# GpSimd's scales for four tiles at once, a ring of eight hidden tiles, and two positions more of lag

## The chip, the cores and the metric

The kernel runs on one core of a Trainium2 chip. The metric is the device time of one execution in microseconds, as a median over several runs. Each engine (TensorE, VectorE, ScalarE, GpSimd, and SyncE for most transfers) works through its own instructions in order; what one engine needs of another it waits for with a semaphore.

## The reference, cut to what matters

The program is four layers on 2048 rows of 256 values: a feed-forward layer with low-rank experts, a quantized mixture of experts, a feed-forward layer with gates, and a filter in frequency space. The change is in the second:

```python
def bitlinear(x, w):
    xn = rmsnorm(x, BIT_EPS)
    xq = activation_quant(xn)      # one scale per row: 127 / max(|xn|), rounded
    wq = weight_quant(w)           # one scale per matrix, values -1, 0, 1
    return xq @ wq.T

def bit_mlp(x, gate_proj_w, down_proj_w):
    gate, y = jnp.split(bitlinear(x, gate_proj_w), 2, axis=-1)
    return bitlinear(jax.nn.silu(gate) * y, down_proj_w)     # hidden: 512 values a row

shared_out = bit_mlp(x_flat, shared_gate_w, shared_down_w)   # all 2048 rows
# softmax router, the best 2 of 8 experts, at most 320 rows for each
for e in range(8):
    routed += w_keep[:, None] * bit_mlp(x_flat, expert_gate_w[e], expert_down_w[e])
```

For each row of the hidden values two numbers are needed before the down product: the mean square and the largest magnitude. From them come the factor with which the row is rounded to whole numbers, and the factor by which the down product is multiplied afterwards. GpSimd computes these.

## The kernel before

**Tiles.** A tile is 128 rows. The shared MLP has 16, the experts have 20 (8 times 320 rows, gathered by expert; every fifth tile, `t % 5 == 2`, holds rows of two experts and is called split: its products are done twice on half-filled operands). `SEQ` is the order of these 36 tiles: 12 shared, 20 expert, 4 shared. Each engine has a loop over positions `g` and does in a position what its loop body says, for tiles at different distances behind `g`. Nothing else sets the order.

**One tile's way**, with the distance in positions behind `g` at which each step stands in its engine's loop:

- TensorE, `turn_rows(g+1)` (L644): transposes the rows of tile g+1 in position g.
- VectorE, `rows_turned(g+2)` (L1435, for a split tile L1432 and L1433): copies them out of PSUM; it is the first thing in VectorE's position g.
- TensorE, `gate_up(g)` (L656): eight or four matmuls into two of four banks.
- ScalarE, `silu(g)` (L1008), VectorE, `hidden(g)` (L1442): gate times up into `hf[:, g % NB]`, then the largest magnitude (L1445).
- ScalarE, `square(g-1)` (L1014): the sum of squares.
- GpSimd, `hidden_scales(k)` (L1813 to L1828): eight small operations for two tiles at once, each waiting for the one before. Two are powers (L1815, L1821). The seventh (L1826) is the factor for rounding, the eighth (L1828) the factor for the output.
- VectorE, `hidden_round(g-3)` (L1449): rounds `hf` in place; it stands last in VectorE's position, behind `hidden`.
- TensorE, `turn_hidden(g-5)` (L664): four transposes of `hf` into the one bank `HT`; they wait for the rounding (`hr`) and for the copy before (`h_tc`).
- ScalarE, `hidden_turned(g-5)` (L1027, split L1023 and L1024): copies them out as `h_t`.
- TensorE, `mlp_down(g-6)` (L673): the down product into the one bank `DN`.
- VectorE or ScalarE, `out_of(g-6)`: for shared tiles L1459, for even expert tiles L1462, both on VectorE ahead of `hidden`; for odd expert tiles L1034 on ScalarE.

`hf` and the small buffer `mst` are rings of `NB = 6` tiles. The matmuls are issued in program order, so what stands in TensorE's loop behind a waiting instruction waits with it.

**Beside it.** GpSimd gathers the rows of the expert tiles (L1790), some ahead of each `hidden_scales`, as `GATHERS` says. `tile_scales` (L1800) makes the factors of five expert tiles once their gathers have landed, as `SCALES` says. In VectorE's positions 4 to 6 the shared weights of one more expert are made ternary, a third each (`w_tern`: two L1176 and two L1182). Weights of the next stage are loaded as 8 pieces, each split into two parts: ScalarE's `s_high` (L996) and VectorE's `s_low` (L1422), in the positions that `PIECES` names, `s_low` as the last thing of VectorE's position. SyncE's loads of the following weights (`types`, L438) wait for the last two `s_low`.

**Behind it.** When the last expert output (position 31's tile) is stored, GpSimd gathers the results by token (L1848), VectorE combines them (L1486, L1488), TensorE transposes them (L697) and the next stage starts (L715), with ScalarE's casts into `x_hi` (L1058). The four shared tiles behind the experts, positions 32 to 35, fall beside these gathers.

Of the kernel before, what the change touches and what calls it, by code (L numbers as in the profile page):

```python
# [9 lines left out]
BF16 = mybir.dt.bfloat16  # L10
F16 = mybir.dt.float16
U32 = mybir.dt.uint32
ALU = mybir.AluOpType
# [5 lines left out]
P = 128  # L19
# [3 lines left out]
KD, KF = D // P, F // P  # L23
PR = 2 * S
NP = N // PR
TP = PR // P
# [18 lines left out]
W2C = 3 * R + D  # L45
ROUND = 1.5 * 2.0 ** 23
DUMP = NS
NB = 6


def need(eng, sem, value):

    if not (isinstance(value, int) and value <= 0):
        eng.wait_ge(sem, value)
# [8 lines left out]
def _program(nc, a, ctx):  # L63
# [14 lines left out]
    keep = Area(base)  # L78
    xs = keep.put("xs", [P, NT, D], F32)
    w_odd = Area(base).put("w_odd", [P, GW + DW], F32)  # L80
    x_hi = keep.put("x_hi", [P, KD, PR], F32R)
    x_lo = keep.put("x_lo", [P, KD, PR], F32R)
    id_f = keep.put("id_f", [P, P], F32)
# [94 lines left out]
    g_sb = r3.put("g_sb", [P, 2, I], F32)  # L178
    hf = r3.put("hf", [P, NB, I], F32)
    h_t = r3.put("h_t", [P, 2, KI, P], BF16)  # L180
    h_ta = r3.put("h_ta", [P, KI, P], BF16)
    h_tb = r3.put("h_tb", [P, KI, P], BF16)
    mst = r3.put("mst", [P, 10, NB], F32)
    m_junk = r3.put("m_junk", [P, I], BF16)
    inv = r3.put("inv", [P, ST], U32)
    ms_s = r3.put("ms_s", [P, NT], F32)
    ms_e = r3.put("ms_e", [P, ST], F32)
    top = Area(nc.sbuf_usable_end // 32 * 32 - 2 * 4096)
# [80 lines left out]
    UP = 2 * R + D  # L269


    LATE = NT - TP
    SEQ = [("shared", t) for t in range(LATE)] + [("expert", t) for t in range(ST)] + [("shared", t) for t in range(LATE, NT)]
    G = len(SEQ)
    AT = {tile: g for g, tile in enumerate(SEQ)}
    PIECES = {AT["expert", 2 * n + 7]: n for n in range(6)}
    PIECES.update({AT["expert", ST - 1] + 7 + n: 6 + n for n in range(2)})
    GATHERS = (5, 3, 2, 2, 2, 1, 1, 1, 1, 2)
    SCALES = {3: 0, 5: 1, 8: 2, 11: 3}
    LAST_Y = AT["expert", ST - 1] + 1  # L280

    def is_split(g):
        kind, t = SEQ[g]
# [2 lines left out]
    def on_act(g):  # L286
        kind, t = SEQ[g]
        return kind == "expert" and t % 2 == 1
# [167 lines left out]
    def _(pe):  # L456
# [203 lines left out]
        def turn_hidden(g):  # L660
            pe.wait_ge(q.hr, g + 1)
            need(pe, q.h_tc, g)
            for k in range(KI):
                last = nc.tensor.transpose(bank[HT][:, k * P:(k + 1) * P], hf[:, g % NB, k * P:(k + 1) * P], id_f[:, :])  # L664
            last.then_inc(q.h_tp, 1)

        def mlp_down(g):
            pe.wait_ge(q.h_tc, g + 1)
            need(pe, q.y_ok, g)
            seq = [(m, w, k) for m, w in weights(g) for k in range(KI)]  # L670
            for n, (m, w, k) in enumerate(seq):
                lhs = h_t[:, g % 2, k, :] if m is None else (h_ta, h_tb)[m][:, k, :]
                last = mm(bank[DN][:, 0:D], lhs, w[:, GW + k * D:GW + (k + 1) * D], start=n == 0, stop=n == len(seq) - 1)  # L673
            last.then_inc(q.dn, 1)
# [3 lines left out]
        pe.wait_ge(q.built2, 4)  # L678
        turn_rows(0)
        turn_rows(1)  # L680
        for g in range(G + 6):
            if 1 <= g < G - 1:
                turn_rows(g + 1)
            if g < G:
                gate_up(g)
            if 0 <= g - 5 < G:
                turn_hidden(g - 5)
            if 0 <= g - 6 < G:
                mlp_down(g - 6)

        def turn_x(p):
            need(pe, q.f_ok, 2 * (p - 1))
# [160 lines left out]
    def _(act):  # L853
# [155 lines left out]

        def square(g):  # L1010
            act.wait_ge(q.hmul, g + 1)
            need(act, q.mch, 8 * ((g - NB) // 2 + 1))
            need(act, q.hsq, g)
            fn(m_junk[:, :], hf[:, g % NB, :], ACT.Square, accum_out=mst[:, 0, g % NB:g % NB + 1]).then_inc(q.hsq, 1)  # L1014

# [13 lines left out]
        def out_of(g):  # L1029
            t = SEQ[g][1]  # L1030
            act.wait_ge(q.dn, g + 1)
            act.wait_ge(q.mch, 8 * (g // 2) + 8)
            need(act, y_out[t % TE], 16 * (t // TE))
            fn(ys[:, t % TE, :], bank[DN][:, 0:D], ACT.Copy, scale=mst[:, 8, g % NB:g % NB + 1]).then_inc(q.y_ok, 1)  # L1034

        for g in range(G + 6):
            if g < G:
                silu(g)
            if g in PIECES:
                if PIECES[g] == 6:  # L1040
                    for k in range(TE):
                        act.wait_ge(y_out[k], 16 * (E // 2))
                s_high(PIECES[g] // 2, PIECES[g] % 2)
            if 0 <= g - 1 < G:
                square(g - 1)
            if 0 <= g - 6 < G and on_act(g - 6):
                out_of(g - 6)
            if 0 <= g - 5 < G:
                hidden_turned(g - 5)

# [98 lines left out]
    def _(v):  # L1151
# [285 lines left out]
        def hidden(g):  # L1437
            kind, t = SEQ[g]
            scale = ms_s[:, t:t + 1] if kind == "shared" else ms_e[:, t:t + 1]
            v.wait_ge(q.silu, g + 1)  # L1440
            need(v, q.h_tp, g - NB + 1)
            stt(hf[:, g % NB, :], bank[YB[g % 2]][:, :], scale, g_sb[:, g % 2, :], ALU.mult, ALU.mult).then_inc(q.hmul, 1)  # L1442
            v.wait_ge(q.hmul, g + 1)
            need(v, q.mch, 8 * ((g - NB) // 2 + 1))
            red(mst[:, 1, g % NB:g % NB + 1], hf[:, g % NB, :], X, ALU.max, apply_absolute_value=True).then_inc(q.hmax, 1)  # L1445

        def hidden_round(g):
            v.wait_ge(q.mch, 8 * (g // 2) + 7)
            ts(hf[:, g % NB, :], hf[:, g % NB, :], mst[:, 7, g % NB:g % NB + 1], ROUND, ALU.mult, ALU.add).then_inc(q.hr, 1)  # L1449

        def out_of(g):
            kind, t = SEQ[g]
            v.wait_ge(q.dn, g + 1)
            v.wait_ge(q.mch, 8 * (g // 2) + 8)
            od = mst[:, 8, g % NB:g % NB + 1]
            if kind == "shared":
                if g == 0:
                    v.wait_ge(q.xs_in, 16)
                stt(xs[:, t, :], bank[DN][:, 0:D], od, xs[:, t, :], ALU.mult, ALU.add).then_inc(q.y_ok, 1)  # L1459
            else:  # L1460
                need(v, y_out[t % TE], 16 * (t // TE))
                ts(ys[:, t % TE, :], bank[DN][:, 0:D], od, None, ALU.mult).then_inc(q.y_ok, 1)  # L1462

        rows_turned(0)
        rows_turned(1)
        for g in range(G + 6):
            if 4 <= g < 4 + WC:
                w_tern(E, 0, g - 4)
            if g + 2 < G:
                rows_turned(g + 2)  # L1470
            if 0 <= g - 6 < G and not on_act(g - 6):
                out_of(g - 6)
            if g < G:
                hidden(g)
            if 0 <= g - 3 < G:
                hidden_round(g - 3)
            if g in PIECES:
                s_low(PIECES[g] // 2, PIECES[g] % 2)

# [181 lines left out]
    def _(g):  # L1661
        ts, tt, copy = nc.gpsimd.tensor_scalar, nc.gpsimd.tensor_tensor, nc.gpsimd.tensor_copy

        def hold(sem, value):


            need(g, sem, value)
            if not isinstance(value, int):
                g.sem_inc(q.pool_held, 1)
# [117 lines left out]
        def gather(first, n):  # L1787

            for t in range(first, first + n):
                g.indirect_dma_start(xg[:, t, :].bitcast(U32), None, q_d, bass.IndirectOffsetOnAxis(ap=inv[:, t:t + 1], axis=0)).then_inc(g_in[t // TE], 16)  # L1790
# [9 lines left out]
                tt(ms_e[:, rows].rearrange("p (t a) -> p t a", a=1), xg[:, rows, D:D + 2].bitcast(F32), tscale[:, rows, 0:1],  # L1800
                   ALU.mult).then_inc(q.msg, 1)

        def hidden_scales(k):


            g, n = 2 * k, 8 * k
            kind, t = SEQ[g]
            assert SEQ[g + 1] == (kind, t + 1)
            ssq, amax, var, r, am, m, rm, a_, od, ra = (mst[:, c, g % NB:g % NB + 2] for c in range(10))
            by = wscale[:, 0, 1:2].broadcast_to([P, 2]) if kind == "shared" else tscale[:, t:t + 2, 1]  # L1810
            hold(q.hsq, g + 2)
            hold(q.hmax, g + 2)
            ts(var, ssq, 1.0 / I, 1e-8, ALU.mult, ALU.add).then_inc(q.mch, 1)  # L1813
            hold(q.mch, n + 1)
            tt(r, var, MHALF.broadcast_to([P, 2]), ALU.pow).then_inc(q.mch, 1)  # L1815
            hold(q.mch, n + 2)
            tt(am, amax, r, ALU.mult).then_inc(q.mch, 1)
            hold(q.mch, n + 3)
            ts(m, am, 1e-5, None, ALU.max).then_inc(q.mch, 1)
            hold(q.mch, n + 4)  # L1820
            tt(rm, m, MONE.broadcast_to([P, 2]), ALU.pow).then_inc(q.mch, 1)  # L1821
            hold(q.mch, n + 5)
            tt(ra, r, rm, ALU.mult).then_inc(q.mch, 1)
            hold(q.mch, n + 6)
            hold(q.hr, g - NB + 2)
            ts(a_, ra, 127.0, None, ALU.mult).then_inc(q.mch, 1)  # L1826
            hold(q.y_ok, g - NB + 2)
            tt(od, m, by, ALU.mult).then_inc(q.mch, 1)  # L1828

        hold(q.tsc, 5)  # L1830
        tile_scales(None)
        hold(q.inv_ok, 1)
        hold(q.rows_ok, 1)
        for k in range(G // 2):
            if k < len(GATHERS):
                gather(sum(GATHERS[:k]), GATHERS[k])
            if k in SCALES:
                tile_scales(SCALES[k])
            hidden_scales(k)


        def gather_rows(p):
# [82 lines left out]
```

## Time and profile before

| | us |
|---|---|
| median of 3 runs | 623.38 (619.87 to 623.83) |
| profiled execution, device time | 622.16 |
| its span in the trace | 620.4 |
| TensorE matmuls busy | 540.7 (87%) |
| VectorE busy | 400.0 (64%) |
| ScalarE busy | 287.0 (46%) |
| GpSimd busy | 169.3 (27%) |
| mean granted TensorE clock | 0.959 |

The busy shares are averages over four stages with different limits. The stage that the change touches begins at about 190 us, and the last expert output is written at 291 us. Behind each row of the timeline, brackets tell how long the engine sat idle before it and what released it. Rows of "x4" are four instructions, with the time from the first start to the last end.

### The profile page before, as it was taken

To read this page: it belongs to the slowest core of one execution; us is meant where nothing else is said; L and a number is where in the kernel's file an instruction comes from. 1 tells how busy PE (TensorE), PEld (TensorE's weight loads), DVE (VectorE), ACT (ScalarE), POOL (GpSimd) and SP (SyncE) were. 2 spreads that over 40 slices of the span, in tenths; PEclk is the share of its full clock that TensorE was granted. 3 is DMA by queue.
4 is the path that set the end of the run, shared out by engine and by line. 5 is a ranking of instruction groups with operands and counts; after the bars stand their busy time and mean duration, and the time that the engine had idled before them with its cause. 6 is when DMAs were issued, how large, how long until landed. Compare 5 with 4: busy or idle time off the path is not lost.

```text
span 620.4 us, 10208 instructions
## 1 busy us (share of the span) xinstructions
PE 540.7 (87%) x3285; PEld 456.7 (74%) x3294; DVE 400.0 (64%) x786; ACT 287.0 (46%) x600; POOL 169.3 (27%) x315
## 2 busy tenths in 40 slices
PE   0898999997836688876599999999999999999995
PEld 0797989886732355554388899888998889988895
DVE  1788897975687999997554544565346653566335
ACT  2546465564414477987243334342343513424232
POOL 2504224140406888656650024000230001000000
PEclk9999999999697899999599999899999999999998
DMA  7663553435060101543451303321243220222101
GB/s 223 207 202 100 159 172 123 144 119 186 20 202 22 26 19 37 156 149 97 155 171 61 107 1 98 108 68 35 73 99 100 68 70 31 69 68 69 35 1 34
DMA packets 28156, 60.25 MB, mean 97 GB/s; under 512 B 4626, under 2 KB 15252, under 8 KB 27988
## 3 DMA queue, kind: packets, MB, share of 16 engines
q1 hardware_dynamic: 25252, 52.07, 26.6%
q0 software_dynamic: 2176, 5.52, 3.6%
q10 hardware_dynamic: 688, 2.16, 1.0%
q8 instruction: 21, 0.34, 0.2%
q14 instruction: 19, 0.16, 0.1%
HBM read 53.96 MB, written 5.78 MB: 96 GB/s over the span
## 4 chain that ended last, share of the span: by engine, by line
PE 69%; DVE 10%; POOL 9%; issue 6%; ACT 2%; SPq 1%; DMA 1%; DVEq 0%; ACTq 0%; POOLq 0%
PE bank L745 22%; PE bank L719 14%; PE bank L551 8%; PE bank L726 7%; PE bank L523 6%; POOL xg L1790 3%; PE bank L772 1%; SPq L319 1%; POOL mst L1815 1%; POOL gat L1848 1%; PE bank L496 1%; PE bank L755 1%; PE bank L715 1%; POOL mst L1821 1%; PE bank L473 1%
## 5 line engine op out<-in xcount | busy, mean ns | idle before, releaser
L1606 DVE SCALAR_TENSOR_TENSOR ring_lo<-bank,ring_hi 128x512 fp32r<-128x512 f32 (+1 forms) x128 | 71.2, 557 | 108.5 <-ACT ring_hi L1114 108.4
L1114 ACT ACTIVATE ring_hi<-bank 128x512 fp32r<-128x512 f32 (+1 forms) x128 | 62.8, 492 | 142.1 <-PE bank L719 74.0
L745 PE MATMUL bank<-ring_hi,sw 128*128 128x512 f32 x256 | 90.6, 394 | 0.3 <-issue 0.3
L719 PE MATMUL bank<-x_hi,sw 128*128 128x512 f32 x240 | 86.4, 404 | 0.0
L745 PEld LDWEIGHTS bank<-ring_hi,sw 128*128 128x128 f32 x256 | 48.5, 190 | 12.2 <-issue 1.1
L1553 DVE TENSOR_TENSOR tw_lo<-raw,tw_hi 128x1024 fp32r<-128x1024 f32 x32 | 39.1, 1223 | 22.8 <-ACT tw_hi L1091 22.8
L719 PEld LDWEIGHTS bank<-x_hi,sw 128*128 128x128 f32 x240 | 46.0, 192 | 10.6
L1853 POOL TENSOR_TENSOR xs<-gat,bias_b 128x1024 f32<-128x1024 f32 (+1 forms) x4 | 9.6, 2394 | 157.2 <-DVE gat L1488 157.2
L745 PE MATMUL bank<-ring_lo,sw 128*128 128x512 f32 x128 | 50.7, 396 | 0.0
L719 PE MATMUL bank<-x_lo,sw 128*128 128x512 f32 x120 | 48.2, 402 | 0.0
L1091 ACT CAST tw_hi<-raw 128x1024 fp32r<-128x1024 f32 x32 | 33.6, 1049 | 27.4 <-DMA raw<-in_wo 27.3
L664 PEld LDWEIGHTS bank<-id_f,hf 128*128 128x128 f32 x144 | 16.4, 145 | 31.9 <-DVE hf L1449 17.1
L664 PE MATMUL bank<-id_f,hf 128*128 128x128 f32 x144 | 23.3, 286 | 18.5 <-ACT h_t L1027 13.2
L551 PE MATMUL bank<-w_hi,h_hi 128*128 128x288 f32 x128 | 38.6, 302 | 0.0
L551 PE MATMUL bank<-w_hi,h_lo 128*128 128x288 f32 x128 | 37.8, 295 | 0.0
L551 PE MATMUL bank<-w_lo,h_hi 128*128 128x288 f32 x128 | 37.6, 294 | 0.0
L745 PE MATMUL bank<-ring_hi,tw_hi 128*128 128x256 f32 x128 | 36.3, 283 | 0.9 <-DVE nets L1503 0.9
L726 PE MATMUL bank<-x_hi,tw_hi 128*128 128x256 f32 x128 | 36.5, 286 | 0.0
L1848 POOL DMA_INDIRECT gat<-y_d,gidx x32 | 33.3, 1041 | 10.9 <-issue 8.5
L745 PE MATMUL bank<-ring_lo,tw_hi 128*128 128x256 f32 x128 | 36.1, 282 | 0.0
L726 PE MATMUL bank<-x_lo,tw_hi 128*128 128x256 f32 x128 | 36.0, 281 | 0.0
L726 PE MATMUL bank<-x_hi,tw_lo 128*128 128x256 f32 x128 | 35.9, 280 | 0.0
(289 smaller groups left out, 1443.9 us busy)
## 6 DMA issues: line engine op xcount, KB each, us to landing
raw<-in_wi SPq DMA_DIRECT2D x16, 512.0 KB, 3.7
raw<-in_wo SPq DMA_DIRECT2D x16, 512.0 KB, 4.3
w_raw<-in_gT SPq DMA_DIRECT2D x10, 512.0 KB, 4.4
w_odd<-in_gT SPq DMA_DIRECT2D x8, 512.0 KB, 4.7
raw<-in_sw SPq DMA_DIRECT2D x8, 512.0 KB, 3.9
b_raw<-in_b SPq DMA_DIRECT2D x7, 384.0 KB, 3.9
w_raw<-in_dT SPq DMA_DIRECT2D x5, 512.0 KB, 3.4
y_d<-ys SPq DMA_DIRECT2D x20, 128.0 KB, 1.7
```

Source lines behind the costliest of these rows:

```text
L523: mm(bank[HB[f % 3]][:, :], w[:, k, fs], x[:, k, :], start=n == 0, stop=False, skip_group_check=True)
L551: last = mm(bank[OB[j]][:, 0:UP], h[:, f, j * P:(j + 1) * P], w[:, f, c0:c0 + UP], start=f == 0 and n == 0, stop=False, skip_group_check=True)
L664: last = nc.tensor.transpose(bank[HT][:, k * P:(k + 1) * P], hf[:, g % NB, k * P:(k + 1) * P], id_f[:, :])
L719: last = mm(out[:, :], w[:, k, fs], x[:, k, :], start=m == 0, stop=m == len(seq) - 1)
L726: last = mm(out[:, 0:S], w[:, k, fs], x[:, k, b * S:(b + 1) * S], start=m == 0, stop=m == len(seq) - 1)
L745: last = mm(out, w[:, f, ms], x[:, columns(st)], start=opens and t == 0, stop=f == KF - 1 and t == 2, skip_group_check=True)
L1091: cp(split_dst(tw1, tw2, c // 4, c % 4, 0), raw[c % 2][:, :]).then_inc(q.thi, 1)
L1114: fn(ring[st % 3][0][:, c], bank[HB[st % 3]][:, c], ACT.Relu).then_inc(q.h4h, 1)
L1553: tt(lo, raw[c % 2][:, :], hi.bitcast(F32), ALU.subtract).then_inc(q.tsp, 1)
L1606: stt(lo[:, c], bank[HB[st % 3]][:, c], 0.0, hi[:, c].bitcast(F32), ALU.max, ALU.subtract).then_inc(q.h4l, 1)
L1790: g.indirect_dma_start(xg[:, t, :].bitcast(U32), None, q_d, bass.IndirectOffsetOnAxis(ap=inv[:, t:t + 1], axis=0)).then_inc(g_in[t // TE], 16)
L1848: g.indirect_dma_start(gat[:, n, :], None, y_d, bass.IndirectOffsetOnAxis(ap=gidx[:, n:n + 1], axis=0)).then_inc(gath[n // 2], 16)
```

## The change

The scales are computed for chunks of four tiles (the last four tiles: two chunks of two), the rings hold eight tiles, rounding stands six positions behind `g`, the transposes of the hidden seven, the down product and the output eight. `h_ta`, `h_tb` and `m_junk` move into memory of `x_hi`. The gathers are grouped as 8, 5, 5, 2, and the last two weight pieces move from 7 and 8 positions behind the last expert tile's to 10 and 11. The order of the 36 tiles is as before: `FRONT` is 12, as `LATE` was.

```diff
-NB = 6
+NB = 8
...
+    lent_at = keep.at
     x_hi = keep.put("x_hi", [P, KD, PR], F32R)
...
+    lent = Area(lent_at)
+    h_ta = lent.put("h_ta", [P, KI, P], BF16)
+    h_tb = lent.put("h_tb", [P, KI, P], BF16)
+    m_junk = lent.put("m_junk", [P, I], BF16)
...
-    LATE = NT - TP
+    FRONT = 12
...
-    PIECES.update({AT["expert", ST - 1] + 7 + n: 6 + n for n in range(2)})
-    GATHERS = (5, 3, 2, 2, 2, 1, 1, 1, 1, 2)
-    SCALES = {3: 0, 5: 1, 8: 2, 11: 3}
+    PIECES.update({AT["expert", ST - 1] + 10 + n: 6 + n for n in range(2)})
+    CHUNKS = (4, 4, 4) + (4,) * 5 + (2, 2)
+    FIRST = [sum(CHUNKS[:c]) for c in range(len(CHUNKS))]
+    CHUNK_OF = [c for c, n in enumerate(CHUNKS) for _ in range(n)]
+    GATHERS = (8, 5, 5, 2)
+    SCALES = {2: (0, 1), 4: (2,), 5: (3,)}
+
+    def chunk_done(g):
+        return 8 * CHUNK_OF[g] + 8 if g >= 0 else 0
...
-        for g in range(G + 6):                       # TensorE
+        for g in range(G + 8):
             if 1 <= g < G - 1:
                 turn_rows(g + 1)
             if g < G:
                 gate_up(g)
-            if 0 <= g - 5 < G:
-                turn_hidden(g - 5)
-            if 0 <= g - 6 < G:
-                mlp_down(g - 6)
+            if 0 <= g - 7 < G:
+                turn_hidden(g - 7)
+            if 0 <= g - 8 < G:
+                mlp_down(g - 8)
...
-            if 0 <= g - 6 < G and on_act(g - 6):     # ScalarE
-                out_of(g - 6)
-            if 0 <= g - 5 < G:
-                hidden_turned(g - 5)
+            if 0 <= g - 8 < G and on_act(g - 8):
+                out_of(g - 8)
+            if 0 <= g - 7 < G:
+                hidden_turned(g - 7)
...
             if g + 2 < G:                            # VectorE
                 rows_turned(g + 2)
-            if 0 <= g - 6 < G and not on_act(g - 6):
-                out_of(g - 6)
+            if 0 <= g - 8 < G and not on_act(g - 8):
+                out_of(g - 8)
             if g < G:
                 hidden(g)
-            if 0 <= g - 3 < G:
-                hidden_round(g - 3)
+            if 0 <= g - 6 < G:
+                hidden_round(g - 6)
...
-        def hidden_scales(k):                        # GpSimd
-            g, n = 2 * k, 8 * k
+        def hidden_scales(c):
+            g, w, n = FIRST[c], CHUNKS[c], 8 * c
...
-            hold(q.hsq, g + 2)
-            hold(q.hmax, g + 2)
+            hold(q.hsq, g + w)
+            hold(q.hmax, g + w)
...
-        for k in range(G // 2):
-            if k < len(GATHERS):
-                gather(sum(GATHERS[:k]), GATHERS[k])
-            if k in SCALES:
-                tile_scales(SCALES[k])
-            hidden_scales(k)
+        for c in range(len(CHUNKS)):
+            if c < len(GATHERS):
+                gather(sum(GATHERS[:c]), GATHERS[c])
+            for i in SCALES.get(c, ()):
+                tile_scales(i)
+            hidden_scales(c)
```

The eight operations of `hidden_scales` stay the same, on `w` columns in place of 2; the waits of the other engines for them go through `chunk_done`.

## Rows read from the trace of the kernel before

**Rows 1.** The chain of waits from 180 to 312 us, its shares by line.
```profile
by line: issue 20.4%; POOL xg L1790 13.3%; POOL mst L1815 6.0%; POOL gat L1848 6.0%; POOL mst L1821 5.4%; DVE hf L1442 5.1%; DVE oh_p L1411 3.3%; DVE hf L1449 2.7%; PE bank L715 2.3%; DMA gat<-y_d,gidx 2.1%; POOL mst L1819 2.1%; POOL mst L1
```

**Rows 2.** VectorE's timeline in one position (start us, us, engine, line, operation, tiles).
```profile
236.14 0.29 DVE L1435 COPY q_t<-bank 128x256 bf16<-128x256 bf16 x1
236.34 0.48 DVE L1459 SCALAR_TENSOR_TENSOR xs<-bank,mst,xs 128x256 f32<-128x256 f32 x1
236.74 0.74 DVE L1442 SCALAR_TENSOR_TENSOR hf<-bank,ms_e,g_sb 128x512 f32<-128x512 f32 x1
237.52 0.69 DVE L1445 TENSOR_REDUCE mst<-hf 128x1 f32<-128x512 f32 x1
238.12 0.48 DVE L1449 TENSOR_SCALAR hf<-hf,mst 128x512 f32<-128x512 f32 x1
238.51 0.22 DVE L1432 COPY q_ta<-bank 128x128 bf16<-128x128 bf16 x1
```

**Rows 3.** TensorE's timeline beside it.
```profile
235.26 1.02 PE L656 MATMUL bank<-wq,q_t 128*128 128x512 bf16 x4
236.59 0.63 PE L664 MATMUL bank<-id_f,hf 128*128 128x128 f32 x4 [0.31 <-ACT h_t L1027]
237.06 0.60 PE L673 MATMUL bank<-wq_s,h_t 128*128 128x256 bf16 x4
237.49 0.28 PE L644 MATMUL bank<-id_b,xg 128*128 128x128 bf16 x2
```

**Rows 4.** Timeline of VectorE and TensorE where the rounding came late.
```profile
226.05 0.49 DVE L1449 TENSOR_SCALAR hf<-hf,mst 128x512 f32<-128x512 f32 x1 [0.89 <-POOL mst L1826]
...
226.59 0.66 PE L664 MATMUL bank<-id_f,hf 128*128 128x128 f32 x4 [0.98 <-DVE hf L1449]
```

**Rows 5.** VectorE's timeline in the stage's start: `hidden(3)`, ternary weights, `hidden(7)`.
```profile
197.88 0.74 DVE L1442 SCALAR_TENSOR_TENSOR hf<-bank,ms_s,g_sb 128x512 f32<-128x512 f32 x1
...
200.63 0.88 DVE L1176 TENSOR_SCALAR wq<-w_raw,wlim 128x512 bf16<-128x512 f32 x2
...
202.74 0.28 DVE L1435 COPY q_t<-bank 128x256 bf16<-128x256 bf16 x1
...
213.90 0.73 DVE L1442 SCALAR_TENSOR_TENSOR hf<-bank,ms_s,g_sb 128x512 f32<-128x512 f32 x1
```

**Rows 6.** GpSimd: first gather, first scales of two tiles, a power on four columns.
```profile
190.90 1.23 POOL L1790 DMA_INDIRECT xg<-q_d,inv  x1 [0.69 <-issue]
...
197.19 0.19 POOL L1813 TENSOR_SCALAR mst<-mst 128x2 f32<-128x2 f32 x1
...
199.95 0.24 POOL L1826 TENSOR_SCALAR mst<-mst 128x2 f32<-128x2 f32 x1
...
L1732 POOL TENSOR_TENSOR cst<-cst,consts x4: 1023/1095/1249, 56.5 to 155.0; 128x4 f32<-128x4 f32 x4
```

**Rows 7.** Timeline: `hidden(35)` and the last expert output.
```profile
286.59 0.74 DVE L1442 SCALAR_TENSOR_TENSOR hf<-bank,ms_s,g_sb 128x512 f32<-128x512 f32 x1
...
290.56 0.47 ACT L1034 ACTIVATE ys<-bank,mst 128x256 f32<-128x256 f32 x1 [1.25 <-PE bank L673]
```

**Rows 8.** VectorE's timeline: a subtraction for the next stage's weights.
```profile
257.29 1.22 DVE L1422 TENSOR_TENSOR sw<-raw,sw 128x1024 fp32r<-128x1024 f32 x1
```

**Rows 9.** Timeline: last shared output, last gather's combine, ScalarE's first cast of type weights.
```profile
299.86 0.48 DVE L1459 SCALAR_TENSOR_TENSOR xs<-bank,mst,xs 128x256 f32<-128x256 f32 x1 [1.20 <-PE bank L673]
...
306.44 0.48 DVE L1486 SCALAR_TENSOR_TENSOR xs<-gat,wts,xs 128x256 f32<-128x256 f32 x1 [1.17 <-DMA gat<-y_d,gidx]
...
311.98 1.04 ACT L1091 CAST tw_hi<-raw 128x1024 fp32r<-128x1024 f32 x1
```

**Rows 10.** TensorE's windows (window, us, busy us, granted clock, DMA, GB/s) and a timeline row.
```profile
198.00:204.00 6.00, 2.46 (x15) 0.98 0.12 28
...
284.00:292.00 8.00, 5.10 (x38) 1.00 0.15 53
...
203.83 1.86 PE L656 MATMUL bank<-wq_s,q_t 128*128 128x512 bf16 x4 [0.46 <-DVE hf L1442]
```

More of the change, by code:

```diff
@@ L180, in _program @@
     h_t = r3.put("h_t", [P, 2, KI, P], BF16)
-    h_ta = r3.put("h_ta", [P, KI, P], BF16)
-    h_tb = r3.put("h_tb", [P, KI, P], BF16)
     mst = r3.put("mst", [P, 10, NB], F32)
-    m_junk = r3.put("m_junk", [P, I], BF16)
     inv = r3.put("inv", [P, ST], U32)
+    lent = Area(lent_at)
+    h_ta = lent.put("h_ta", [P, KI, P], BF16)
+    h_tb = lent.put("h_tb", [P, KI, P], BF16)
+    m_junk = lent.put("m_junk", [P, I], BF16)
+    assert lent.at <= lent_at + KD * PR * 4
     ms_s = r3.put("ms_s", [P, NT], F32)
@@ L269, in _program @@
     UP = 2 * R + D
-    LATE = NT - TP
-    SEQ = [("shared", t) for t in range(LATE)] + [("expert", t) for t in range(ST)] + [("shared", t) for t in range(LATE, NT)]
+    FRONT = 12
+    SEQ = [("shared", t) for t in range(FRONT)] + [("expert", t) for t in range(ST)] + [("shared", t) for t in range(FRONT, NT)]
     G = len(SEQ)
@@ L1011, in square @@
             act.wait_ge(q.hmul, g + 1)
-            need(act, q.mch, 8 * ((g - NB) // 2 + 1))
+            need(act, q.mch, chunk_done(g - NB))
             need(act, q.hsq, g)
@@ L1031, in out_of @@
             act.wait_ge(q.dn, g + 1)
-            act.wait_ge(q.mch, 8 * (g // 2) + 8)
+            act.wait_ge(q.mch, chunk_done(g))
             need(act, y_out[t % TE], 16 * (t // TE))
             fn(ys[:, t % TE, :], bank[DN][:, 0:D], ACT.Copy, scale=mst[:, 8, g % NB:g % NB + 1]).then_inc(q.y_ok, 1)
-        for g in range(G + 6):
+        for g in range(G + 8):
             if g < G:
@@ L1443, in hidden @@
             v.wait_ge(q.hmul, g + 1)
-            need(v, q.mch, 8 * ((g - NB) // 2 + 1))
+            need(v, q.mch, chunk_done(g - NB))
             red(mst[:, 1, g % NB:g % NB + 1], hf[:, g % NB, :], X, ALU.max, apply_absolute_value=True).then_inc(q.hmax, 1)
         def hidden_round(g):
-            v.wait_ge(q.mch, 8 * (g // 2) + 7)
+            v.wait_ge(q.mch, chunk_done(g) - 1)
             ts(hf[:, g % NB, :], hf[:, g % NB, :], mst[:, 7, g % NB:g % NB + 1], ROUND, ALU.mult, ALU.add).then_inc(q.hr, 1)
@@ L1453, in out_of @@
             v.wait_ge(q.dn, g + 1)
-            v.wait_ge(q.mch, 8 * (g // 2) + 8)
+            v.wait_ge(q.mch, chunk_done(g))
             od = mst[:, 8, g % NB:g % NB + 1]
@@ L1465, in _ @@
         rows_turned(1)
-        for g in range(G + 6):
+        for g in range(G + 8):
             if 4 <= g < 4 + WC:
@@ L1801, in tile_scales @@
                    ALU.mult).then_inc(q.msg, 1)
-        def hidden_scales(k):
-            g, n = 2 * k, 8 * k
+        def hidden_scales(c):
+            g, w, n = FIRST[c], CHUNKS[c], 8 * c
             kind, t = SEQ[g]
-            assert SEQ[g + 1] == (kind, t + 1)
-            ssq, amax, var, r, am, m, rm, a_, od, ra = (mst[:, c, g % NB:g % NB + 2] for c in range(10))
-            by = wscale[:, 0, 1:2].broadcast_to([P, 2]) if kind == "shared" else tscale[:, t:t + 2, 1]
-            hold(q.hsq, g + 2)
-            hold(q.hmax, g + 2)
+            assert SEQ[g + w - 1] == (kind, t + w - 1) and g % NB + w <= NB
+            ssq, amax, var, r, am, m, rm, a_, od, ra = (mst[:, k, g % NB:g % NB + w] for k in range(10))
+            by = wscale[:, 0, 1:2].broadcast_to([P, w]) if kind == "shared" else tscale[:, t:t + w, 1]
+            hold(q.hsq, g + w)
+            hold(q.hmax, g + w)
             ts(var, ssq, 1.0 / I, 1e-8, ALU.mult, ALU.add).then_inc(q.mch, 1)
             hold(q.mch, n + 1)
-            tt(r, var, MHALF.broadcast_to([P, 2]), ALU.pow).then_inc(q.mch, 1)
+            tt(r, var, MHALF.broadcast_to([P, w]), ALU.pow).then_inc(q.mch, 1)
             hold(q.mch, n + 2)
@@ L1820, in hidden_scales @@
             hold(q.mch, n + 4)
-            tt(rm, m, MONE.broadcast_to([P, 2]), ALU.pow).then_inc(q.mch, 1)
+            tt(rm, m, MONE.broadcast_to([P, w]), ALU.pow).then_inc(q.mch, 1)
             hold(q.mch, n + 5)
@@ L1824, in hidden_scales @@
             hold(q.mch, n + 6)
-            hold(q.hr, g - NB + 2)
+            hold(q.hr, g - NB + w)
             ts(a_, ra, 127.0, None, ALU.mult).then_inc(q.mch, 1)
-            hold(q.y_ok, g - NB + 2)
+            hold(q.y_ok, g - NB + w)
             tt(od, m, by, ALU.mult).then_inc(q.mch, 1)
```

## The prediction, as made before the change was run

> **What bounds the kernel now.** I began with the page: TensorE does most of the chain that ended last, but in the matmul stages at both ends, which the change leaves alone. It touches one stretch, the 36 tiles of the quantized MLP, from about 190 us to the last expert output at 291. So the second view is the chain of waits from 180 to 312 us [rows 1]: behind "issue", the GpSimd gathers (L1790) and scales (L1815, L1821) are among the first of its lines. GpSimd ends the waits of the first half of the stage. But a chain names one releaser at a time; what takes over when GpSimd is out of the way must be read from the timelines of the other engines.
>
> The third view is one quiet position on VectorE [rows 2]. Starts are 236.14 (turned rows copied out of PSUM, L1435), 236.34 (output), 236.74 (gate times up, `hidden`), 237.52 (maximum), 238.12 (rounding, L1449), and 238.51 for the next copy. A position is 2.37 us and VectorE has no gap in it. So where GpSimd is on time, VectorE's own work is the bound.
>
> The fourth view is TensorE in the same stretch [rows 3]. In position g it turns the rows of tile g+1, does gate and up of g, turns the hidden of an old tile and does the down product of the one before. The transposes of the hidden begin at 236.59; counted from the first of them they are tile 12, in position 17. They need tile 12's rounding, which VectorE did in its position 15, just ahead of its start on position 16 at 236.14. TensorE runs one position ahead and is held back by this rounding, two positions old. From these transposes to the end of the next turned rows it is 237.49 + 0.28 - 236.59 = **1.18 us**. When the rounding is last, the transposes follow its end closely: it ends at 226.05 + 0.49 = 226.54, they start at 226.59 [rows 4]. I take 0.05 us for every hand-over between the two engines.
>
> **The change, part by part.** *Distances.* Rounding moves from three positions behind `hidden` to six, the transposes from five to seven, the down product and the output from six to eight. GpSimd gains room; but the distance from rounding to transposes falls from two positions to **one**. That is the step on which the forecast rests. TensorE's position g now waits, before `turn_hidden(g-7)`, for the last arithmetic of VectorE's position g-1. And VectorE's position g-1 opens with `rows_turned(g+1)`, whose transposes TensorE does as the first thing of its position g. Behind the waiting transposes are queued the down product and `turn_rows(g+2)`, for which VectorE's position g waits. So the two engines take turns in a closed loop of one position. Before, the loop went over two: 3.74 us for two positions, under their 2 x 2.37.
>
> One turn, from [rows 2, 3, 4]: copy to `hidden` 0.60, to the maximum 0.78, to rounding 0.60, rounding 0.48, hand-over 0.05, TensorE 1.18, hand-over 0.05: **3.74 us**. Where ScalarE does the output (odd expert tiles) 0.40 goes: 3.34. Gate and up of the next tile (1.02) lies inside VectorE's part, so it costs nothing.
>
> *Start.* `hidden(3)` starts at 197.88 [rows 5]. Its maximum ends a step 1.38 later, at 199.26, and the wait for GpSimd's first scales is gone. Positions 4 to 6 each hold a third of the ternary weights, 202.74 - 200.63 = 2.11, then copy 0.20, `hidden` 0.78, maximum 0.60: 3.69 each, to 210.33. First rounding 0.48, then TensorE: 0.05 + 0.47 + 0.28 + 0.05 (no down product yet), copy 0.20: `hidden(7)` at **211.9**, against 213.90 now. A gain of 2.0.
>
> *GpSimd.* Eight gathers now stand ahead of its first chain. Five took 197.19 - 190.90 = 6.29 [rows 6], so eight take 10.1 and end at 201.0. The chain of two tiles took 199.95 + 0.24 - 197.19 = 3.0 to the rounding factor. On four columns a power takes at the median 1.10; were both simply added, the chain would take 5.2. The factor is there by 206.2 at the latest, and it is wanted at 210.3: nothing. Later chains have four positions of over 3.3 us for 5.2 of chain and at most 6.3 of gathers. GpSimd leaves the path; the gathers only come earlier.
>
> *From `hidden(7)` to `hidden(35)`*, 28 steps. In 8 of them (odd, from 21 to 35) ScalarE does the output: 20 x 3.74 + 8 x 3.34 = 101.5. The four expert tiles split between two experts add a second copy, 4 x 0.14, and three of their down products fall in these steps, at some 0.43 (twice four matmuls, the spacing in [rows 3]): +1.9. The last step needs no turned rows and shrinks to 1.86, the one before loses 0.3: -1.8. So `hidden(35)` starts at 211.9 + 101.6 = **313.5**. It is 286.59 now [rows 7]: +26.9. The eight subtractions of L1422 cost nothing more: one starts 0.39 after the rounding's start and takes 1.22 [rows 8], 1.61 in all, inside the 0.48 + 1.28 of rounding and TensorE's turn. They were in VectorE's line before; their cover is the loop itself.
>
> *Tail.* The last expert output (tile 31) comes four positions behind position 35, where it was two, and there is no `hidden` left to fill them. Each goes transposes 0.47, down 0.60, output 0.40, rounding 0.48, hand-overs 0.10: 2.05. That is 1.86 + 4 x 2.05 = 10.1, against 290.56 + 0.47 - 286.59 = 4.4 now: +5.7. What follows keeps its distance from that output. The last gather ends at +15.4 (306.44), the four late shared tiles at +8.8 (299.86) [rows 9]; with two subtractions moved three positions later I put these at 11.5, and the combines of the first gathers still fit. SyncE's first type weights are queued behind these subtractions and come some 4 us later against the path; ScalarE wants them only at 311.98, at +21. Nothing.
>
> *Clock.* The granted clock fell to half behind a stretch in which TensorE was busy 2.46 of 6.0 us [rows 10], four gate matmuls then taking 1.86 us in place of 1.02. The new start leaves TensorE idle for longer, up to 211 us. Doubling 1.18 for one turn or so is +1.3 (nothing to 3.5).
>
> *Moved buffers* (`h_ta`, `h_tb`, `m_junk` inside `x_hi`): nothing. Nobody uses `x_hi` between the first stage's matmuls and the casts behind the last gathers, which cover it.
>
> Sum: 26.9 + 5.7 + 1.3 = **+33.9** on the profiled execution's 622.16: 656.1. That execution lies 1.2 under the median of the three runs and inside their spread, so I say **656.5**.
>
> **Rivals.** *A: the loop and a falling clock.* TensorE's busy time a turn is 1.02 + 0.63 + 0.60 + 0.28 = 2.53 of 3.74, 68%. For: 41% was followed by the lower level (1.2 GHz). Against: at 5.10 of 8.0 us, 64%, the clock stayed at its upper level, 2.4 GHz [rows 10]. At half clock a turn would be up to 1.18 longer and TensorE busy nearly all of it, which should bring the level back; half of the 28 turns make +16, **672**, all of them 689. The Trainium skill ("TensorE: Matmul & The Clock Gate", section "A second HAM failure mode: psum-queue depth-cycling") says that short idles between groups of matmuls, repeated each iteration, make the clock swing; by that rule the time would be rival A's, and the row at 64% speaks against it here.
>
> *B: not slower.* The place is the wait of `turn_hidden` for the rounding. If TensorE's lead over VectorE is such that one position suffices, VectorE's 2.37 stays the bound. Then the start gains 2.0, and the GpSimd waits from `hidden(7)` to `hidden(16)` another 22.8 - 9 x 2.37 = 1.5, while two further tail positions cost some 2.5: **621**, no change, 618.5 at best. It decides where TensorE's part plus hand-overs (1.28) fits in VectorE's slack within a position; the rows show no slack at all. Against it also: the transposes are seen waiting on this very rounding when it was two positions away.
>
> *C: the loop binds in part*, ScalarE or a late GpSimd setting some steps, or a turn 0.3 shorter than summed: about 646, or with late scales above the forecast.
>
> **How the numbers follow.** Forecast 0.74, A 0.16, B 0.05, C 0.05. The range is 646 to 671: below, each of the 28 turns 0.3 shorter and 2 off the tail; above, the clock low for nearly half of the turns. B and A's upper part are left out. A measurement of this kernel tells about 1% from no change. Not even B's best reaches 1% faster, so faster has 0.02, within 1% 0.05, slower 0.93.
>
> **What would show it.** Right: `hidden` (L1442) every 3.7 us, and 3.3 where L1462 and L1459 are absent; VectorE's copy L1435 with an idle of about 1.2 us behind TensorE L644 each position; the transposes L664 idle behind VectorE L1449, some 1.4 us each; no wait of L1449 on GpSimd; `hidden(35)` near 313.5 and the last ScalarE output near 323.5. A clock row under 0.9 between 215 and 313 us would speak for A. Positions near 2.4 us would make the prediction wrong. So would L1449 waiting for GpSimd: then the four-tile chain, not the loop, set the pace.

## The result, and the profile after

The changed kernel takes 659.08 us at the median (655.03 to 663.31), the kernel before 623.24; the ratio is 1.0585, with a 95% interval from 1.0546 to 1.0623. Its profiled execution took 656.44 us with a span of 654.7, 34.3 more than before in both.

Line numbers are 9 higher than before from the second half of the file on: `hidden` is L1451, rounding L1458, the transposes of the hidden L673, the down product L682, the turned rows L653, their copy L1444, outputs L1468, L1471 and L1043.

VectorE's timeline in one position of the loop (start us, us, engine, line, operation, tiles, and in brackets the idle time before it and who ended it):

```profile
244.67 0.47 DVE L1468 SCALAR_TENSOR_TENSOR xs<-bank,mst,xs 128x256 f32<-128x256 f32 x1
245.07 0.74 DVE L1451 SCALAR_TENSOR_TENSOR hf<-bank,ms_e,g_sb 128x512 f32<-128x512 f32 x1
245.84 0.69 DVE L1454 TENSOR_REDUCE mst<-hf 128x1 f32<-128x512 f32 x1
246.44 0.48 DVE L1458 TENSOR_SCALAR hf<-hf,mst 128x512 f32<-128x512 f32 x1
248.22 0.29 DVE L1444 COPY q_t<-bank 128x256 bf16<-128x256 bf16 x1 [1.30 <-PE bank L653]
248.43 0.47 DVE L1468 SCALAR_TENSOR_TENSOR xs<-bank,mst,xs 128x256 f32<-128x256 f32 x1
```

and TensorE's beside it:

```profile
246.98 0.66 PE L673 MATMUL bank<-id_f,hf 128*128 128x128 f32 x4 [1.69 <-DVE hf L1458]
247.47 0.60 PE L682 MATMUL bank<-wq_s,h_t 128*128 128x256 bf16 x4
247.91 0.28 PE L653 MATMUL bank<-id_b,xg 128*128 128x128 bf16 x2
248.02 1.03 PE L665 MATMUL bank<-wq,q_t 128*128 128x512 bf16 x4
```

In [rows 2] VectorE went from its rounding to the next copy in 0.39 us. Here rounding starts at 246.44 and the copy at 248.22, behind an idle of 1.30 us that TensorE's turned rows end. TensorE in its turn had waited 1.69 us for the rounding. In [rows 3] it waited only 0.31, and not for the rounding but for ScalarE's copy of the turned hidden of the tile before, as the rows of the kernel before beside it show:

```profile
235.75 0.48 DVE L1449 TENSOR_SCALAR hf<-hf,mst 128x512 f32<-128x512 f32 x1
235.78 0.67 ACT L1027 ACTIVATE h_t<-bank,consts 128x512 bf16<-128x512 f32 x1
```

The rounding ended at 236.23, the copy at 236.45, and the transposes started at 236.59. In the changed kernel `hidden` starts at 245.07 and next at 248.82, 3.75 us later. The two engines take turns.

The waits summed from 190 to 320 us (who waited for whom: us, times, longest):

```profile
PE bank L673 <- DVE hf L1458: 42.6, 29, 2.9
...
DVE q_t L1444 <- PE bank L653: 28.2, 26, 2.3
...
DVE q_ta L1441 <- PE bank L653: 4.9, 4, 1.7
```

No wait of rounding for GpSimd is left, against the 0.89 us of one such wait in [rows 4].

The stage's start, all engines:

```profile
199.20 0.74 DVE L1451 SCALAR_TENSOR_TENSOR hf<-bank,ms_s,g_sb 128x512 f32<-128x512 f32 x1
...
202.52 0.49 POOL L1822 TENSOR_SCALAR mst<-mst 128x4 f32<-128x4 f32 x1
...
206.80 0.24 POOL L1835 TENSOR_SCALAR mst<-mst 128x4 f32<-128x4 f32 x1
...
211.90 0.48 DVE L1458 TENSOR_SCALAR hf<-hf,mst 128x512 f32<-128x512 f32 x1
...
212.43 1.11 PE L673 MATMUL bank<-id_f,hf 128*128 128x128 f32 x4 [2.91 <-DVE hf L1458]
...
214.00 0.74 DVE L1451 SCALAR_TENSOR_TENSOR hf<-bank,ms_s,g_sb 128x512 f32<-128x512 f32 x1
```

`hidden(3)` starts 1.3 us later than in [rows 5]; this lies ahead of the first step that the change touches, and the twelve kernels' profiles spread from 197.2 to 199.7 there. GpSimd's first chain on four columns is done at 207.04, and VectorE reaches the first rounding, which needs it, only at 211.90. The transposes then take 1.11 us, not 0.63: the clock is at its lower level. TensorE's windows (window, length, busy, granted clock, DMA, GB/s):

```profile
208.00:214.00 6.00, 3.09 (x12) 0.50 0.19 44
...
214.00:220.00 6.00, 4.64 (x18) 0.65 0.05 12
...
220.00:312.00 92.00, 56.45 (x378) 1.00 0.20 59
```

In the loop TensorE was busy 61% of the time, and the granted clock stayed at 1.00, the level of 2.4 GHz.

The tail, from `hidden(35)` to the last expert output and the next stage's first matmul:

```profile
316.62 0.73 DVE L1451 SCALAR_TENSOR_TENSOR hf<-bank,ms_s,g_sb 128x512 f32<-128x512 f32 x1
...
322.68 0.47 ACT L1043 ACTIVATE ys<-bank,mst 128x256 f32<-128x256 f32 x1 [2.10 <-PE bank L682]
...
323.05 0.68 ACT L1036 ACTIVATE h_t<-bank,consts 128x512 bf16<-128x512 f32 x1
...
323.88 0.63 PE L673 MATMUL bank<-id_f,hf 128*128 128x128 f32 x4 [1.24 <-ACT h_t L1036]
...
327.04 0.47 ACT L1043 ACTIVATE ys<-bank,mst 128x256 f32<-128x256 f32 x1 [1.81 <-PE bank L682]
...
344.66 0.55 PE L724 MATMUL bank<-x_hi,sw 128*128 128x256 f32 x1
```

From 316.62 to the output's end at 327.51 it is 10.9 us, against 4.4 in [rows 7]. An output and the copy of the turned hidden stand one behind the other on ScalarE, and the next transposes wait for the copy.

Where the 34.3 us came from: +1.3 ahead of `hidden(3)`; -1.2 from there to `hidden(7)` (14.8 against 16.0); +29.9 for the 28 positions to `hidden(35)` (102.6 against 72.7); +6.4 for the tail; 0.0 from the last output to the next stage's first matmul (17.15 against 17.16); and -2.2 in the stages behind, of which the last section tells.

### The profile page after: what moved, and what is told of

It reads as the page before. It is cut to its first block, busy times and chain, and to the rows that moved or that the text cites. A ratio compares the mean times of both kernels' runs of the same rounds, so it can differ in the third digit from the quotient of the medians.

```text
span 654.7 us, 10134 instructions
## 1 busy us (share of the span) xinstructions
PE 544.0 (83%) x3294; PEld 456.6 (70%) x3294; DVE 401.2 (61%) x786; ACT 290.3 (44%) x600; POOL 150.6 (23%) x251
## 4 chain that ended last, share of the span: by engine, by line
PE 71%; DVE 15%; issue 7%; ACT 2%; POOL 1%; SPq 1%; DMA 1%; DVEq 0%; ACTq 0%; POOLq 0%
PE bank L754 21%; PE bank L728 13%; PE bank L560 8%; PE bank L735 7%; PE bank L532 6%; DVE hf L1451 4%; PE bank L673 3%; PE bank L682 2%; DVE hf L1458 2%; PE bank L781 1%; PE bank L505 1%; PE bank L764 1%; SPq L328 1%; PE bank L724 1%; PE bank L482 1%
## 5 line engine op out<-in xcount | busy, mean ns | idle before, releaser
L1615 DVE SCALAR_TENSOR_TENSOR ring_lo<-bank,ring_hi 128x512 fp32r<-128x512 f32 (+1 forms) x128 | 71.1, 556 | 107.1 <-ACT ring_hi L1123 107.0
L673 PE MATMUL bank<-id_f,hf 128*128 128x128 f32 x144 | 24.5, 294 | 50.2 <-DVE hf L1458 46.5
L673 PEld LDWEIGHTS bank<-id_f,hf 128*128 128x128 f32 x144 | 15.7, 145 | 67.2 <-DVE hf L1458 64.2
L754 PE MATMUL bank<-ring_hi,tw_lo 128*128 128x256 f32 x128 | 35.8, 280 | 0.0
```

The source lines that it names most:

```text
L754: last = mm(out, w[:, f, ms], x[:, columns(st)], start=opens and t == 0, stop=f == KF - 1 and t == 2, skip_group_check=True)
L1615: stt(lo[:, c], bank[HB[st % 3]][:, c], 0.0, hi[:, c].bitcast(F32), ALU.max, ALU.subtract).then_inc(q.h4l, 1)
```

## The experiments

Theory: rounding and transposes stand one position apart, and that closes a loop through both engines. Rivals: GpSimd's chain of four, the lag itself or the ring of eight, TensorE's own work. A change of one `hidden_round` distance below means that line of VectorE's loop alone.

Each ratio is to the kernel before as it was measured beside it.

| kernel | median us | ratio to before (95%) | `hidden(7)` to `hidden(35)`, us |
|---|---|---|---|
| before | 621.98 to 623.24 | | 72.7 |
| changed | 659.08 | 1.0585 (1.0546 to 1.0623) | 102.6 |
| e1_before_round4 | 657.55 | 1.0552 (1.0484 to 1.0620) | 101.3 |
| e2_after_round5 | 627.51 | 1.0087 (1.0058 to 1.0115) | 75.2 |
| e3_after_turn8 | 639.86 | 1.0273 (1.0221 to 1.0325) | 85.1 |
| e4_after_down_first | 642.10 | 1.0291 (1.0230 to 1.0352) | 89.4 |
| e5_round5_loads | 623.76 | 1.0042 (1.0002 to 1.0081) | 73.5 |
| e6_round5_all | 620.57 | 0.9975 (0.9943 to 1.0006) | 71.1 |
| e7_turn8_loads | 628.69 | 1.0107 (1.0063 to 1.0151) | 75.5 |
| e8_after_gate_twice | 664.89 | 1.0685 (1.0652 to 1.0719) | 106.2 |
| e9_before_swap | 622.24 | 0.9995 (0.9960 to 1.0030) | 72.0 |
| e10_before_gate_twice | 635.95 | 1.0223 (1.0197 to 1.0249) | 86.6 |

**The distance alone, in the kernel before** (`e1_before_round4`):

```diff
-            if 0 <= g - 3 < G:
-                hidden_round(g - 3)
+            if 0 <= g - 4 < G:
+                hidden_round(g - 4)
```

> The kernel before with one number changed: rounding four positions behind g in place of three, so that it stands one position ahead of the transposes (five), as in the changed kernel. Ring of six, chunks of two, gathers and lags of the rest as before. Loop theory: the two engines take turns here too, 3.74 us a position (3.34 where ScalarE does the output), hidden(35) near 315.5 in place of 286.6, the tail 1.6 longer: some 652 to 655 us. Rival (the cost comes from the larger lag, the ring of eight or the chunks of four): about 623, as before, or a little less since GpSimd gets one position more.

Measured 657.55: one distance changed gives nearly the whole loss. Of the 29.9 us that the changed kernel lost in the 28 positions it gives 28.6, and of the 6.4 in the tail 3.0; that its median still comes within 1.5 us of the changed kernel's is in part chance, since the stages behind took 315.1 us in its profile and 310.0 in the other. It lies 2.5 over the range expected; `hidden(35)` came at 316.7 (315.5 expected), the tail was 7.4 (6.0). Timeline of VectorE and TensorE:

```profile
243.16 0.48 DVE L1449 TENSOR_SCALAR hf<-hf,mst 128x512 f32<-128x512 f32 x1
...
243.70 0.66 PE L664 MATMUL bank<-id_f,hf 128*128 128x128 f32 x4 [1.69 <-DVE hf L1449]
...
244.94 0.29 DVE L1435 COPY q_t<-bank 128x256 bf16<-128x256 bf16 x1 [1.30 <-PE bank L644]
```

The rounding ends at 243.64, the transposes start at 243.70, and the next copy waits 1.30 us for TensorE, as in the changed kernel. Chunks, ring and lag are those of before here, so none of them is needed for the turn. The 3.4 us of tail that e1 does not have are left for the two further positions of lag.

**Two positions again, with the rest of the change** (`e2_after_round5`, `hidden_round(g - 5)`; `e3_after_turn8`, transposes at 8, down product and output at 9):

> The changed kernel with rounding five positions behind g in place of six: two positions between rounding and transposes again, chunks of four and lags kept. Loop theory: positions fall back to 2.4 us (pairs with a weight piece 5.5), the start keeps its gain of 2 us, GpSimd has two positions (4.7 us) for a chain of about 4 us and may just hold rounding up after gathers; two tail positions more cost 2 to 3 us: 619 to 625 us. Rival (GpSimd's four-tile chain or the lag sets the pace): L1449's successor waits for GpSimd in every fourth position, and the time stays above 635.

> The changed kernel with the transposes eight and the down product and output nine positions behind g, rounding left at six: two positions between them, restored from the other side; GpSimd keeps its three positions. Loop theory: positions of 2.4 us again, no wait of rounding for GpSimd, but one tail position more than in the changed kernel: 620 to 627 us. Rival (any larger lag costs): slower than the changed kernel's 659.

In e2 the loop is gone: quiet positions take 2.36 to 2.37 us and the 28 positions 75.2. The median is 627.5, though, 2.5 over the range expected, and e3's 639.9 missed its range by 13. The loop theory alone does not explain these two. In e2, position 12 waited for GpSimd. Timeline of GpSimd and ScalarE:

```profile
224.18 0.42 POOL L1809 TENSOR_TENSOR ms_e<-xg,tscale 128x5 f32<-128x5 f32 x2
...
224.57 0.69 ACT L1017 ACTIVATE g_sb<-bank,ms_e 128x512 f32<-128x512 f32 x1 [2.56 <-POOL ms_e L1809]
```

`silu(12)`, of the first expert tile, waited 2.56 us for `tile_scales`, which stands behind five gathers. In e3 there was more. Timeline of SyncE's queue, ScalarE and TensorE:

```profile
258.05 0.32 SPq L416 DMA_DIRECT2D y_d<-ys  x1
...
258.41 0.43 SPq L412 DMA_DIRECT2D raw<-in_sw  x1
...
262.11 1.04 ACT L1005 CAST sw<-raw 128x1024 fp32r<-128x1024 f32 x1 [2.91 <-DMA raw<-in_sw]
...
264.50 0.63 PE L673 MATMUL bank<-id_f,hf 128*128 128x128 f32 x4 [3.72 <-ACT h_t L1036]
...
265.88 1.91 PE L665 MATMUL bank<-wq,q_t 128*128 128x512 bf16 x4
```

SyncE's queue issues a piece of the next stage's weights (258.41) behind a store of an expert output (258.05). One position more of lag for the outputs is one less of lead for the load. ScalarE waited 2.91 us for it, TensorE's transposes 3.72 behind that, and the gate matmuls after so long an idle ran at half clock (1.91 us). Four such waits came to 9.6 us.

**The loads issued earlier** (`e5_round5_loads` on e2, `e7_turn8_loads` on e3):

```diff
+        s_load(1, 0)
         for t in range(ST):
             y_store(t)
-            for n in range(6):
-                if t == 2 * n + 1:
+            for n in range(1, 6):
+                if t == 2 * n - 1:
                     s_load(n // 2 + 1, n % 2)
```

> Rounding at five as in e2_after_round5, and SyncE's loads of weight pieces 2 to 7 issued two expert outputs earlier in its queue. In e2 ScalarE waited up to 0.7 us for such a transfer and positions 26 and 27 took 4.1 and 3.6 us where 3.5 and 2.0 were usual. Theory that the larger lag of the outputs, behind which SyncE's loads are queued, took the loads' lead away: those positions fall back, 2 to 3 us less than e2's 627.5, 624 to 626. Rival (a falling clock or ScalarE's own work made them long): 627 as before.

> Transposes at eight and output at nine as in e3_after_turn8, and SyncE's loads of weight pieces issued two expert outputs earlier. In e3 ScalarE waited 9.6 us in four waits for these transfers, and positions 24 to 32 took 4.1 us on average where 2.75 were usual. Theory of the loads' lost lead: some 10 to 13 us less than e3's 639.9, 627 to 631. Rival (the lag of nine itself, through rings and banks, is the cost): 638 to 640, no change.

e7 took 628.69, inside its range, and e5 623.76, 0.2 under the 624 expected. The queue cost e3 11 us of its 17. What e7 keeps over the kernel before is a tail of 10.0 us and a wait of 3.74 us of `silu(12)` for `tile_scales`, against a shorter start. Between e2 and e5 lie nearly 4 us. Of these 1.8 lie in the 28 positions and go with the loads. The other 2.2 are a tail of 8.5 us in place of 10.7, and they go with the clock: both tails hold the same instructions and much the same waits, but from 292 to 296 us the granted clock was 0.50 in e2's profile and 1.00 in e5's. That the earlier loads kept it up is not shown.

**All repairs on e2** (`e6_round5_all`), and ScalarE's order alone in the kernel before (`e9_before_swap`). In ScalarE's loop, here with the distances of e6:

```diff
-            if 0 <= g - 8 < G and on_act(g - 8):
-                out_of(g - 8)
             if 0 <= g - 7 < G:
                 hidden_turned(g - 7)
+            if 0 <= g - 8 < G and on_act(g - 8):
+                out_of(g - 8)
```

and in e6 `tile_scales` ahead of `gather` in GpSimd's loop, with e5's loads.

> As e5_round5_loads, with two edits more: GpSimd makes the expert tiles' factors (tile_scales) ahead of the gathers of a chunk in place of behind them, and ScalarE copies the turned hidden out of PSUM ahead of its output, in place of behind it. Theory: the 2.6 us that silu(12) waited for GpSimd in e2 go (about 1.5 us on the path), and the tail, in which each position waited for the copy behind an output, gets 1 to 3 us shorter: 619 to 623, level with the kernel before or just under it. Rival (the eight positions of lag cost the tail by TensorE's own work): 623 to 625.

> The kernel before with one edit: ScalarE copies the turned hidden out of PSUM ahead of its output, in place of behind it. Theory: in the loop VectorE is the bound and nothing changes; in the tail one or two positions are 0.4 shorter: 622 to 623, no change that can be measured. Rival (ScalarE's copy sets the expert tiles' positions): 5 us less or more.

e6 took 620.57, e9 622.24. Timeline of ScalarE and TensorE in e6's tail (its lines are 10 higher than before, not 9):

```profile
286.62 0.69 ACT L1037 ACTIVATE h_t<-bank,consts 128x512 bf16<-128x512 f32 x1
...
287.45 0.63 PE L674 MATMUL bank<-id_f,hf 128*128 128x128 f32 x4 [0.24 <-ACT h_t L1037]
...
288.71 0.47 ACT L1044 ACTIVATE ys<-bank,mst 128x256 f32<-128x256 f32 x1
...
288.95 0.63 PE L674 MATMUL bank<-id_f,hf 128*128 128x128 f32 x4 [0.43 <-ACT h_t L1037]
```

Transposes follow each other in 1.50 us; in e5, with the output ahead of the copy, every second one came only after 2.30. In the kernel before the same swap changed nothing that can be measured, as was expected: the ratio is 0.9995, and its tail is 4.0 us in place of 4.4. In e6 the 28 positions take 71.1 us, 1.6 less than before, and `hidden(35)` starts at 282.1 in place of 286.6; but the last expert output ends at 289.18, only 1.9 earlier, as eight positions of lag still leave four tiles to drain behind position 35. With a ratio of 0.9975 (0.9943 to 1.0006) e6 can't be told from the kernel before. No version tried beats it clearly.

**What is inside the turn, what beside it.** `e4_after_down_first` puts `mlp_down(g - 8)` ahead of `turn_hidden(g - 7)` in TensorE's loop of the changed kernel:

> The changed kernel with TensorE's down product of a position put ahead of the transposes it stood behind; the distance of one position stays. Loop theory: the down product (0.43 us from start to start) goes out of the turn, since it then runs while VectorE works: 3.74 becomes 3.31, 28 times 0.43 = 12 us less, 645 to 648 us. Rival (ScalarE or a longer chain than the one summed sets 3.75): no change, 657 to 660.

Timeline of TensorE and VectorE:

```profile
242.68 0.60 PE L682 MATMUL bank<-wq_s,h_t 128*128 128x256 bf16 x4
...
243.83 0.48 DVE L1458 TENSOR_SCALAR hf<-hf,mst 128x512 f32<-128x512 f32 x1
...
244.36 0.66 PE L673 MATMUL bank<-id_f,hf 128*128 128x128 f32 x4 [1.08 <-DVE hf L1458]
...
244.86 0.28 PE L653 MATMUL bank<-id_b,xg 128*128 128x128 bf16 x2
...
245.17 0.23 DVE L1441 COPY q_ta<-bank 128x128 bf16<-128x128 bf16 x1 [0.86 <-PE bank L653]
```

The down product (242.68) now runs while VectorE works, and between transposes and turned rows there is 0.50 us in place of 0.93. Quiet positions take 3.32, and 3.75 - 3.32 is the 0.43 expected. The 28 positions are 13.2 shorter (12 expected), and the tail, which the sum for e4 had left out, 2.1; so 642.1 lies 3 under its range.

`e8_after_gate_twice` and `e10_before_gate_twice` issue the gate and up matmuls twice (`for n, (m, w, k) in enumerate(seq + seq)`, `start` and `stop` set for each pass), in the changed kernel and in the one before:

> The changed kernel with the matmuls of gate and up issued twice for every tile (the second time over the first, same values): 0.86 us more TensorE work a position, 1.7 for a split tile. Loop theory: this work lies beside VectorE's part of the turn, in which TensorE idles 1.3 to 1.4 us, so it costs nothing but where a split tile's exceeds the idle and at the start, where the clock is low: 659 to 664. Rival (TensorE's own work is the bound of the slower positions): 28 times 0.86, 683 or more.

> The same doubling in the kernel before. There TensorE idles 0.3 us in a quiet position of 2.37, so about 0.55 us of the 0.86 show in each of some 30 positions where nothing else is waited for, less in the pairs with a weight piece: 632 to 642. Were it free here too, 623, TensorE would have had more room than the timeline shows.

TensorE's timeline in e8, then in e10:

```profile
248.40 1.89 PE L665 MATMUL bank<-wq,q_t 128*128 128x512 bf16 x7
...
251.12 0.66 PE L673 MATMUL bank<-id_f,hf 128*128 128x128 f32 x4 [0.82 <-DVE hf L1458]
```

```profile
239.88 1.89 PE L656 MATMUL bank<-wq,q_t 128*128 128x512 bf16 x8
...
241.61 0.60 PE L664 MATMUL bank<-id_f,hf 128*128 128x128 f32 x4
```

In e8 TensorE still waits 0.82 us for the rounding, and quiet positions take 3.75 us as without the doubling; what was added, 5.8 us in all and 0.9 over the expected range, is in split positions (3.6 us in the 28 positions of the profile) and behind position 35, where this profile ran at a granted clock of 0.50 from 324 to 354 us. In e10 TensorE does not wait at all, a position takes 2.71, and the same edit costs 13.5 us. A quiet position thus pays 0.34 us for the doubling in the kernel before (0.55 was reckoned) and nothing in the changed one: TensorE's idle there is waiting, and its own work is not the bound.

## Why the prediction was right

- *The loop.* 3.74 us a turn was summed, 3.75 measured; 3.34 without VectorE's output, 3.36 to 3.37 measured. TensorE's part 1.18 was 1.21, the hand-overs 0.05 were 0.06 and 0.03. e1 shows that the distance is the cause, e2 that restoring it from the changed kernel's side takes it away. Two readings beside it were off. The idle of the transposes, put at some 1.4 us, was 1.69. And TensorE was not "held back by this rounding" in the quiet position of [rows 3]: ScalarE's copy ended that wait, 0.22 us after the rounding's end. The transposes waited for the rounding in [rows 4], where it came late. The sum does not rest on this, but the argument against rival B was weaker than it was put.
- *Start.* A gain of 2.0 by `hidden(7)`, with 1.3 given back to the clock, was forecast. Against `hidden(3)` it came to 1.2. Of the missing 0.8, 0.5 lie in the last step to `hidden(7)` (3.47 against 2.95 reckoned), in which the transposes took 1.11 us, and 0.3 in the three positions with the ternary weights. Position 7 to 8 took 4.73, 1.0 over a normal turn, with transposes at 1.12 us. So the clock's term was some 1.5 in place of 1.3.
- *GpSimd.* Ready by 206.2 at the latest, it was said, from a start at 201.0; the chain began at 202.52, 1.3 of which is the later start of everything, and ended at 207.04. It had 4.9 us to spare. Right as to its cost, nothing.
- *Tail.* 10.1 was forecast, 10.9 measured. The term left out ScalarE, whose copy stands behind its output; TensorE waited 1.24 us for it in two positions.
- *After the tail.* Nothing was forecast, and 17.15 against 17.16 us is nothing. The later weight loads were covered.
- *Rival A, the clock.* In the profiled execution the level held through the loop at 61% busy (by single operations 68% had been reckoned; they overlap). The Trainium skill's rule ("TensorE: Matmul & The Clock Gate", section "A second HAM failure mode: psum-queue depth-cycling") of short idles that make the clock swing did not bite here: 1.00 over 92 us with an idle of 1.69 us a position. After the longer idle in e3 (3.72 us) gate matmuls took 1.91 us. Of the four executions, two took 655.0 and 656.4 us at a mean granted clock of 0.956 and 0.958, the other two 661.7 and 663.3 at 0.938 and 0.935. Where the clock was lower in those two is not on record, so the level in the loop is shown for the profiled one alone.
- *Rival B* priced a kernel without the loop at 621. e2 is that kernel, and it took 627.5. The terms that were wrong are the two further tail positions, put at 2.5 (its tail was 10.7 against 4.4, in part at half clock, and 8.5 in e5 at the upper level), and two that were missing: the lead of the weight loads, of which the prediction counted only the last two, and `tile_scales` behind five gathers. The changed kernel covers the loads, as two positions, one of them with a weight piece, last 7.1 us there and not 5.5.

The sum of 656.1 stood for the profiled execution, which took 656.44. That it is closer than its terms is luck: a later start (+1.3) and a longer tail (+0.8) were met by the 2.2 us that the stages behind gave back. The median lies 2.6 over the 656.5 forecast, between the two pairs of executions.

## What to carry to other kernels

In a loop written out for several in-order engines, count the positions between each pair of steps on different engines, and follow the cycle: if engine A's position opens with what B hands it, and B waits in that position for what A does last, the period is the sum of both parts. A larger lag that is not shared out to every hand-over can shorten one of them. And what stands in a queue behind a lagged step (here the weight loads behind SyncE's stores) lags with it: move it forward by as much.

## What the runs showed of the hardware

The granted clock can fall while TensorE is never idle, and does so in one execution and not in another. In the next stage stand 24 matmuls with two columns each; then full ones follow. Timeline row and TensorE's window (as above: window, length, busy, granted clock, DMA, GB/s) of the kernel before:

```profile
385.23 2.74 PE L755 MATMUL bank<-nets,g_sb 128*128 128x2 f32 x24
...
388.00:392.00 4.00, 4.00 (x11) 0.57 0.44 134
```

and the same place in the changed kernel:

```profile
421.01 2.73 PE L764 MATMUL bank<-nets,g_sb 128*128 128x2 f32 x24
...
424.00:428.00 4.00, 4.00 (x19) 1.00 0.37 128
```

The clock was 0.57 for four microseconds in the one and 1.00 in the other, with TensorE busy throughout. The time from the next stage's first matmul to the end was 312.2 us before, 310.0 in the changed kernel, 315.1, 315.1, 315.7 and 315.0 in e1, e3, e4 and e6, and 309.7 to 310.0 in the other six. So one profile of this kernel is good to some 3 us either way. No edit changes the work of these stages, and e6's twelve executions alone spread from 617.9 to 625.0 us, so the edits are hardly the cause. Why the clock falls in some executions only, these runs do not tell.
